# Turning the softmax tile P with VectorE blocks and a DRAM bounce in place of TensorE transposes

## What was changed

The transposes on TensorE and the copy from PSUM are gone. VectorE transposes Pn in blocks of 32x32, within each block, into Pb, where two units stand side by side. For each two units SyncE stores Pb (128 x 1536, 384 KB) to a DRAM buffer pd and then, once the store has completed, loads it back in four DMAs in which the blocks change places: 32 partitions each, in pieces of 768 bytes. The values read PTs in strides of 32 columns and come five units after the scores. The projections use four PSUM banks in turn instead of three.

```diff
--- before.py
+++ after.py
@@ -29,6 +29,7 @@
 PAIRS = 8
 KEPT = 10
 ROWS_LAST = 13
+LAG = 5
 XSLOT_A = [0, 1, 2, 3, 4, 5, 6, 7, 0, 1, 2, 3, 4, 5, 7, 0, 1]
 NEG = -1.0e30
 
@@ -254,7 +255,7 @@
     events = {}
     slot = [0]
     marks["banks"] = list(bank["last"])
-    bank["of"] = 3
+    bank["of"] = 4
     bank["at"] = 0
     units = [0]
     at_u = []
@@ -269,21 +270,20 @@
         units[0] += 1
         at_u.append((pr, t))
         late = events.setdefault(k, [])
-        if u >= 3:
-            late.append(lambda: go(("values", u - 3, *at_u[u - 3])))
+        if u >= LAG:
+            late.append(lambda: go(("values", u - LAG, *at_u[u - LAG])))
         late.append(lambda: go(("scores", u, pr, t)))
-        if u >= 2:
-            late.append(lambda: go(("turn", u - 2, *at_u[u - 2])))
         events.setdefault(k + 1, []).append(lambda: go(("exp", u, pr, t)))
         events.setdefault(k + 3, []).append(lambda: go(("norm", u, pr, t)))
+        if u % 2:
+            events.setdefault(k + 3, []).append(lambda: go(("swap", u // 2)))
         return k
 
     def end_units(k):
-        u = units[0] - 1
-        for late, kind, v in ((2, "values", u - 2), (4, "turn", u - 1), (6, "values", u - 1),
-                              (6, "turn", u), (8, "values", u)):
+        u = units[0] - LAG
+        for i, late in enumerate((2, 3, 4, 6, 7)):
             events.setdefault(k + late, []).append(
-                lambda kind=kind, v=v: go((kind, v, *at_u[v])))
+                lambda v=u + i: go(("values", v, *at_u[v])))
 
     xc_free = deque([(0, "proj", PAIRS - 1, 3), (1, "proj", PAIRS - 1, 4),
                      (2, "proj", PAIRS - 1, 4)])
@@ -378,7 +378,6 @@
     xc_free.append((7, "wo", NQ - 1, 3))
 
     bank["of"] = 5
-    bank["last"][3] = ("dve_pt", units[0] - 1)
     bank["last"][4] = ("dve_o", units[0] - 1)
 
     def load_x2(t):
@@ -436,6 +435,7 @@
     x2d = nc.dram_tensor("x2d", [KEPT * 128, D], F32, kind="Internal")
     xn2d = nc.dram_tensor("xn2d", [128, 16 * 14 * 128], BF16, kind="Internal")
     od = nc.dram_tensor("od", [128, 16 * NQ * 128], BF16, kind="Internal")
+    pd = nc.dram_tensor("pd", [2 * 128, 1536], BF16, kind="Internal")
 
     ctx = ExitStack()
     base = (nc.sbuf_base + 31) // 32 * 32
@@ -474,8 +474,9 @@
     xn2T = [at(f"xn2T{g}", xoff[g], 16 * 128 * GROUPS[g][1], BF16) for g in range(NG)]
     Praw = [at(f"Praw{s}", 68 * K + 3072 * s, 768, F32) for s in range(2)]
     Pn = [at(f"Pn{s}", 74 * K + 1536 * s, 768, BF16) for s in range(2)]
-    PTs = [at(f"PTs{s}", 77 * K + 1536 * s, 768, BF16) for s in range(2)]
+    Pb = [at(f"Pb{s}", o, 1536, BF16) for s, o in enumerate((77 * K, 87 * K))]
     ost = [at(f"ost{s}", 80 * K + 1536 * s, 768, BF16) for s in range(3)]
+    PTs = [at(f"PTs{s}", 90 * K + 3072 * s, 1536, BF16) for s in range(2)]
     slab = [120 * K, 96 * K]
     wS = {(n, s): at(f"w{n}S{s}", slab[s] + 8 * K * j, 4096, BF16)
           for j, n in enumerate("kqv") for s in range(2)}
@@ -523,7 +524,6 @@
     p45 = psum("p45", 1024)
     p67 = psum("p67", 1024)
     pT = p67.bitcast(BF16)
-    pPT = R4[3].bitcast(BF16)
     pS = [p67, p45]
     LG = 512
 
@@ -615,6 +615,20 @@
                     s = xslot[("a", t)]
                     e.dma_start(x1d[t * 128:(t + 1) * 128, :], Xa[s][:, :]).then_inc(
                         *S(f"x1_stored{s}").mark(t, 16))
+            elif kind == "swap":
+                v = st[1]
+                sp.wait_ge(S("dve_pb"), 2 * v + 1)
+                if v >= 2:
+                    sp.wait_ge(S("pe_o"), 2 * v - 3)
+                row = (v % 2) * 128
+                e.dma_start(pd[row:row + 128, :], Pb[v % 2][:, :]).then_inc(
+                    *S(f"p_kept{v % 2}").mark(v, 16))
+                sp.wait_ge(S(f"p_kept{v % 2}"), v)
+                for q in range(4):
+                    e.dma_start(view(PTs[v % 2], 0, (384, 4), (1, 384), p0=32 * q, p=32),
+                                bass.AP(pd, row * 1536 + q * 384,
+                                        [[1536, 32], [32 * 1536, 4], [1, 384]])).then_inc(
+                        *S(f"p_turned{v % 2}").mark(v, 16))
             elif kind == "values":
                 _, u, pr, t = st
                 g = GROUP_OF[t]
@@ -898,37 +912,24 @@
                                    Qb[s][:, h * NQ * 128 + t * 128: h * NQ * 128 + (t + 1) * 128],
                                    Kb[s][:, key: key + w], start=True, stop=True)
                 ins.then_inc(*S("pe_s").mark(u))
-            elif kind == "turn":
-                _, u, pr, t = st
-                b = u % 2
-                j0, c0, w = unit(t)
-                pe.wait_ge(S("dve_pn"), (u, 1))
-                if u:
-                    pe.wait_ge(S("dve_pt"), u - 1)
-                else:
-                    pe.wait_ge(S(marks["banks"][3][0]), marks["banks"][3][1])
-                for h in range(2):
-                    for j in range(j0, 3):
-                        o = h * 384 + j * 128
-                        ins = e.transpose(pPT[:, o:o + 128], Pn[b][:, o:o + 128], idb[:, :])
-                ins.then_inc(*S("pe_pt").mark(u))
             elif kind == "values":
                 _, u, pr, t = st
                 s = pr % 2
-                b = u % 2
+                b = u // 2 % 2
                 j0, c0, w = unit(t)
                 g = GROUP_OF[t + 1]
-                pe.wait_ge(S("dve_pt"), u)
-                pe.wait_ge(S("act_p"), (min(u + 1, n_units - 1), 1))
+                pe.wait_ge(S(f"p_turned{b}"), u // 2)
+                pe.wait_ge(S("act_p"), (min(u + LAG - 2, n_units - 1), 1))
                 if u >= 2:
                     pe.wait_ge(S("dve_o"), u - 2)
                 pe.wait_ge(S("act_kv"), ("v", pr, g, GROUPS[g][1] - 1))
                 for h in range(2):
                     for j in range(j0, 3):
                         o = (t - 1 + j) * 256 + h * 128
-                        ins = e.matmul(pS[(u + 1) % 2][:, h * 512 + 384:(h + 1) * 512],
+                        ins = e.matmul(pS[(u + LAG) % 2][:, h * 512 + 384:(h + 1) * 512],
                                        Vb[s][:, o:o + 128],
-                                       PTs[b][:, (h * 3 + j) * 128:(h * 3 + j + 1) * 128],
+                                       view(PTs[b], (u % 2) * 192 + (h * 3 + j) * 32,
+                                            (384, 4), (1, 32)),
                                        start=(j == j0), stop=(j == 2))
                 ins.then_inc(*S("pe_o").mark(u))
             elif kind == "wo":
@@ -1049,37 +1050,35 @@
                 a = att[u % 4]
                 dve.wait_ge(S("act_p"), (u, 1))
                 e.reciprocal(a[:, 4:6], a[:, 2:4]).then_inc(*S("dve_rs").mark(u))
+                if u >= 2:
+                    dve.wait_ge(S("dve_pb"), u - 2)
+                if t == 0:
+                    e.memset(view(Pn[b], 0, (384, 2), (1, 128)), 0.0).then_inc(
+                        *S("dve_rs").mark((u, "none")))
                 dve.own(S("dve_rs"))
-                if u >= 2:
-                    dve.wait_ge(S("pe_pt"), u - 2)
                 for h in range(2):
                     e.tensor_scalar_mul(Pn[b][:, h * 384 + c0:(h + 1) * 384],
                                         Praw[b][:, h * 384 + c0:(h + 1) * 384],
                                         a[:, 4 + h:5 + h]).then_inc(*S("dve_pn").mark((u, h)))
-            elif kind == "turn":
-                _, u, pr, t = st
-                b = u % 2
-                j0, c0, w = unit(t)
-                dve.wait_ge(S("pe_pt"), u)
-                if u >= 2:
-                    dve.wait_ge(S("pe_o"), u - 2)
-                if j0:
-                    out, src = (view(x, 128, (384, 2), (1, 256)) for x in (PTs[b], pPT))
-                else:
-                    out, src = PTs[b][:, :], pPT[:, 0:768]
-                e.tensor_copy(out, src).then_inc(*S("dve_pt").mark(u))
+                v = u // 2
+                dve.own(S("dve_pn"))
+                if v >= 2:
+                    dve.wait_ge(S(f"p_kept{v % 2}"), v - 2)
+                e.transpose(view(Pb[v % 2], (u % 2) * 192, (384, 4), (32, 6), (1, 32)),
+                            view(Pn[b], 0, (32, 4), (128, 6), (1, 32))).then_inc(
+                    *S("dve_pb").mark(u))
             elif kind == "values":
                 _, u, pr, t = st
                 g = GROUP_OF[t]
                 a, n = QGROUPS[g]
                 q = ost_of[(pr, g)]
                 dve.wait_ge(S("pe_o"), u)
-                if u + 3 < n_units:
-                    dve.wait_ge(S("pe_s"), u + 3)
+                if u + LAG < n_units:
+                    dve.wait_ge(S("pe_s"), u + LAG)
                 if q >= 3:
                     dve.wait_ge(S(f"o_stored{q % 3}"), ((q - 3) // NG, (q - 3) % NG))
                 e.tensor_copy(view(ost[q % 3], (t - a) * 128, (n * 128, 2), (1, 128)),
-                              view(pS[(u + 1) % 2], 384, (512, 2), (1, 128))).then_inc(
```

(1 more changed line is left out.)

## What the kernel has to compute

```python
scaling = HEAD_DIM ** (-0.5)               # 16 heads of 128
q = split_heads(hidden_states @ Wq)
k = split_heads(hidden_states @ Wk)
v = split_heads(hidden_states @ Wv)
# mask: 0 where blocks of 64 tokens are at most 2 apart, -1e30 elsewhere
scores = jnp.einsum('bhsd,bhtd->bhst', q, k) * scaling + mask[None, None]
attn = jax.nn.softmax(scores.astype(jnp.float32), axis=-1).astype(q.dtype)
out = jnp.einsum('bhst,bhtd->bhsd', attn, v)
...
return out @ Wo
```

## Baseline

| what | value |
|---|---|
| median of the runs | 1892.42 us |
| profiled execution | 1891.19 us, span 1889.6 us (slowest core) |
| TensorE (PE) busy | 1817.6 us, 96% |
| VectorE (DVE) busy | 776.1 us, 41% |
| ScalarE (ACT) busy | 542.0 us, 29% |
| 950 to 1050 us: PE / DVE / ACT busy | 100.00 / 46.42 / 34.87 us |
| same stretch: granted clock, DMA share | 1.00, 0.31 |
| 1250 to 1350 us: PE busy, DMA share | 100.00 us, 0.75 |
| stores od<-ost, issue to landing, 48 in all | shortest 1.8, median 2.0, longest 12.3 us |
| first and last start of the transposes of P | 508.6 and 1337.2 us |

### Its profile

The page is one execution under the profiler, slowest core; times in us unless marked ns, Lnnn a source line. Parts: engine busy times, 40 slices in busy tenths (PEclk is TensorE's granted clock), DMA queues, the critical chain, the costliest instruction groups (busy, mean ns, idle before and its releaser), DMA issues.

```text
span 1889.6 us, 35199 instructions; the slowest of 8 cores (1880.6 to 1889.6 us)
## 1 busy us (share of the span) xinstructions
PE 1817.6 (96%) x13748; PEld 1208.0 (64%) x13748; DVE 776.1 (41%) x1767; ACT 542.0 (29%) x1259; POOL 78.3 (4%) x96
## 2 busy tenths in 40 slices
PE   2889799999999999999999999999999999999998
PEld 2654556655777777777777777776444455655576
DVE  3124654652544453544454444445212432242331
ACT  1222333332433333333333333332000121322231
POOL 2000000000000000000000000010100000000000
PEclk7899899999999999999999999999999999999999
DMA  9942522329806060422406060397694392133012
GB/s 193 162 93 93 187 79 68 146 92 171 168 17 79 8 80 11 56 33 34 57 9 79 12 79 12 54 159 250 177 254 166 46 178 92 43 134 112 32 50 77
DMA packets 130817, 181.64 MB, mean 96 GB/s; under 512 B 3680, under 2 KB 116384, under 8 KB 120032
## 3 DMA queue, kind: packets, MB, share of 16 engines
q0 software_dynamic: 90048, 112.24, 33.1%
q1 hardware_dynamic: 40176, 67.12, 10.1%
q10 hardware_dynamic: 432, 0.05, 0.0%
HBM read 178.37 MB, written 59.77 MB: 126 GB/s over the span
## 4 chain that ended last, share of the span: by engine, by line
PE 91%; DMA 4%; DVE 1%; ACT 1%; issue 1%; POOL 0%; DVEq 0%; ACTq 0%; POOLq 0%; SPq 0%
PE R L876 24%; PE R L801 19%; PE R L871 13%; PE R L943 10%; PE R L851 5%; PE p L801 5%; PE R L832 4%; DMA Ob<-od 2%; PE p L929 2%; PE R L913 2%; PE p L783 2%; PE p L897 2%; DMA W2b<-w2p 1%; PE p L832 1%; PE p L851 1%
## 5 line engine op out<-in xcount | busy, mean ns | idle before, releaser
L876 PE MATMUL R<-xn2T,wkS 128*128 128x384 bf16 (+1 forms) x1536 | 251.5, 317 | 0.0
L871 PE MATMUL R<-wvS,xn2T 128*128 128x256 bf16 x2176 | 250.6, 273 | 0.0
L876 PE MATMUL R<-xn2T,wqS 128*128 128x384 bf16 (+1 forms) x1536 | 238.0, 308 | 0.0
L871 PEld LDWEIGHTS R<-wvS,xn2T 128*128 128x128 bf16 x2176 | 211.6, 98 | 27.3
L943 PE MATMUL R<-Wo,Ob 128*128 128x512 bf16 x1024 | 223.0, 379 | 3.7 <-DMA Ob<-od 3.7
L801 PE MATMUL R<-xnTa,W1a 128*128 128x384 bf16 (+2 forms) x1344 | 210.6, 318 | 7.9 <-ACT xnTa L1123 5.4
L1081 DVE CAST ost<-p 128x256 bf16<-128x256 f32 x128 | 54.3, 424 | 351.2 <-PE p L897 351.2
L876 PEld LDWEIGHTS R<-xn2T,wkS 128*128 128x128 bf16 x1536 | 148.3, 98 | 76.4
L876 PEld LDWEIGHTS R<-xn2T,wqS 128*128 128x128 bf16 x1536 | 148.3, 98 | 68.5
L801 PE MATMUL R<-xnTc,W1c 128*128 128x384 bf16 (+1 forms) x1216 | 185.4, 309 | 0.0
L943 PEld LDWEIGHTS R<-Wo,Ob 128*128 128x128 bf16 x1024 | 99.7, 98 | 122.1 <-issue 4.1
(11 more groups left out here) (103 smaller groups left out, 1795.0 us busy)
## 6 DMA issues: line engine op xcount, KB each, us to landing
Xa<-x POOLq DMA_DIRECT2D x16, 1024.0 KB, 6.7
x1d<-Xa SPq DMA_DIRECT2D x16, 1024.0 KB, 4.0
Xc<-x1d POOLq DMA_DIRECT2D x16, 1024.0 KB, 12.4
y<-Xc SPq DMA_DIRECT2D x15, 1024.0 KB, 5.5
x2d<-Xc SPq DMA_DIRECT2D x10, 1024.0 KB, 5.5
Xc<-x2d POOLq DMA_DIRECT2D x10, 1024.0 KB, 9.4
wkS<-wk POOLq DMA_DIRECT2D x8, 1024.0 KB, 13.7
wqS<-wq POOLq DMA_DIRECT2D x8, 1024.0 KB, 21.1
```

Source lines behind the costliest of these rows:

```text
L871: ins = e.matmul(bank(i)[:, 0:256], xn2T[g][:, c * sw + k * 128: c * sw + (k + 1) * 128], ws[:, c * 256:(c + 1) * 256], start=(c == 0), st ...
L876: ins = e.matmul(bank(i)[:, 0:w], ws[:, c * 256 + k * 128: c * 256 + (k + 1) * 128], xn2T[g][:, c * sw: c * sw + w], start=(c == 0), stop= ...
```

## On the chip

Slower: a run takes 4.4% more time than it did.

The kernel became slower: 1976.7 us against 1892.47 us before, a ratio of 1.0438 with a 95% interval of 1.042 to 1.0456.

What follows compares the result with a forecast made beforehand. TensorE was taken to set the time in the attention stage. From 1892 us, less 50 for the removed transposes, plus 20 for stalls on the DRAM round trip, came 1862 us, range 1835 to 1905.

Steps and rivals of the forecast that it cites:

- Stall cost: Attention stage: TensorE waiting for P's trip through DRAM beside other loads, entered in the sum as 20 us.
- the term of the seven pairs: Attention stage, all pairs but the last: each loses about 1 us to its slab loads.
- The last pair: Attention's last pair, with Wo arriving: two or three stalled swaps of up to 7 us each, 15 to 20 us.
- The landing time beside a slab: Stores of 192 KB beside a slab load take 4.2 us in the median, 9.6 us beside the Wo load.
- The slack between store and values: About 15 us from swap to values, minus some 3 for softmax, hides a round trip of about 5 us.
- The transposes' price: TensorE in attention: removing the transposes saves 0.39 us in each of 128 units, 50 us, all on the path.
- The fourth bank: Projections' PSUM banks: a fourth one frees nothing, as no wait on banks is seen.
- The gain carried to the end: Whole kernel: the 50 us saved in attention comes off the total time in full, with 20 us added back.
- VectorE off the path: VectorE in attention: block transpose of 0.6 to 1.6 us, at most 1 us more per 6.4 us unit, off the path.
- The way to the other side: Loads landing in 15 us stall every pair, together 100 us, about 1940 us; slower by over 0.2% given chance 0.22.

## Afterwards

### Why the prediction was wrong

The prediction was 1862 us (1835 to 1905) and the kernel took 1976.7 us. It had the mechanism, a round trip through DRAM that is hidden on quiet queues and not beside bulk loads, and mis-sized what that costs. It also took the gain as carried to the end. The main cause: TensorE waits for P to come back from DRAM. With the same stores and loads issued and nothing waiting for them, the kernel took 1896.16 us, so these waits, with the lower clock behind them, cost 80.5 us.

- **Stall cost, forecast at 20 us: wrong, 80.5 us.** The step that failed is the term of the seven pairs beside their slab loads, put at 1 us each. (With 15 to 20 us for the last pair the terms make 22 to 27 us; the sum took 20.) When the last pair starts, the kernel is already 59.0 us behind the one in which nothing waits. A pair took 106.8 us, 9.5 us over the 97.3 us it takes without the bounce. Without the slab loads of six pairs the kernel took 1913.2 us and the pairs had no wait, so 62 to 64 us hang on slab traffic.
- **The last pair, forecast at 15 to 20 us: right in the number, in part by luck.** Without those slab loads, what remains over the kernel in which nothing waits is 17 us (1913.2 less 1896.2). The forecast had two or three stalled swaps of up to 7 us each. On core 1 three swaps stalled, for 36.1 us together and up to 23.3 us each. The total comes out low because these waits replace waits for the attention output that follows (24.4 us against 48.7 us on core 7).
- **Waits are not the loss.** On core 1 the waits for P add up to 81.4 us, close to 80.5 us, but that is chance. Core 2 waited only 60.5 us for P and finished 1.5 us earlier. The lower clock behind each wait adds to the loss, and the shorter waits for the attention output take from it.
- **Why it was too small.** The landing time beside a slab was read from a 4.2 us median of stores, which mixes those beside a slab load with those on quiet queues. Beside a slab one store took 8.1 us and the loads of two swaps up to 8.8 and 10.8 us; in the last pair, beside the attention output and x1 loads, they took up to 24.1 and 21.4 us. The slack between store and values, forecast as 15 us less 3, was about right: trips of 16.2 and 19.9 us cost 3.48 and 4.95 us, so it was 12.7 and 14.9 us. The lower clock was left out: behind a wait TensorE was granted 0.57 for 4 us.
- **The transposes' price, forecast at 50 us: about right, 42 us.** Without transposes and without waits a pair took 97.3 us against 102.6 us. That is 0.33 us for each of its 16 units, against the 0.39 us read from one weight load to the next. The fourth bank frees nothing, as forecast: a block of six transposes takes 0.34 us in the chain before, which is all of the gain.
- **The gain carried to the end: wrong.** With no bounce at all the kernel took 1883.5 us, 9 to 10 us less than before, although the last pair began 35.6 us earlier. The forecast summed gain and stalls and looked at no load of the next stage. TensorE reached the output projection sooner and waited 32.4 us for its loads. Values five units behind delay the last three Wo loads, which wait for the last values of the seventh pair: they came 49.2 us after the first one, and 33.9 us after it before the change. They also delay the attention output's first load, which waits for the last pair's values to be stored; which of the two delays ends TensorE's first wait isn't shown. Two loads of W1 (weights of the last stage, 2 MB each) went out right ahead of a load of the attention output, which landed 44 us after issue. With the values three units behind alone it took 1872.9 us, with the W1 loads later alone 1858.1 us, with both 1844.0 to 1845.1 us, 48 us below the kernel before. So the gain was there to be had, but not with these loads issued when they were.
- **VectorE off the path: right.** Its block transpose takes 0.98 us for 128x768, in the forecast's 0.6 to 1.6 us, and no wait of TensorE names it. By the Trainium skill ("VectorE: DVE Perf Modes", "The three transpose paths") VectorE turns blocks of 32x32 only, so the blocks need another carrier. The code here uses such blocks, and no run tries others. The carrier, not VectorE, is the cost here.
- **Extra traffic, not priced by itself: 12.7 us.** It falls in the last pair and the output projection, since the pairs before take the same 97.3 us with and without it.

The sum from before: 1892.5 us, less 9 without the bounce (1883.5), plus 12.7 for its traffic (1896.2), plus 80.5 for its waits (1976.7). The way to the other side named in the forecast, a stall of about 5 us for a swap or two in every pair, is near what happened; it was given too small a chance. Its condition, loads that land in 15 us, was not met beside the two slab stalls looked at (8.8 and 10.8 us): store and loads together used up the slack.

### What to carry to other kernels

A round trip through DRAM on the path must be priced at its longest landing beside the bulk loads of the kernel, never at a median over quiet and busy times, and each wait it causes with the slow clock behind it. When work is taken off the busiest engine, ask which loads the next stage needs and what releases them: a stage reached 35 us earlier finds loads that were just in time before. Putting a consumer further behind also holds its buffers longer, and with them the loads that reuse that memory.

### What the runs showed of the hardware

A 384 KB store from VectorE's tile landed in 2.6 us in the median and 24.1 us at worst in one and the same kernel, the slow ones beside bulk loads of 1 to 2 MB; a 96 KB load went from 1.9 to 21.4 us. After a 4.95 us wait of TensorE the granted clock was 0.57 over the next 4 us, so that wait cost about 1.7 us beyond its own length. Reading P in strides of 32 columns cost TensorE nothing that shows: the six matmuls of the values take 0.50 us either way. Six 128x128 transposes among other matmuls took 0.34 us of TensorE's time, though one of them shows as 219 ns.
